# Second attention in sixteen phases of two heads, with the turned maxima joined to the queries by an identity product and a ScalarE copy

## The diff under test

- **Phases.** 16 phases m of one head pair and 512 queries (`phase`): group m // 4, pair m // 2 % 2, query half m % 2. A phase has 8 rounds of `first`, 16 `second` and 8 `values`. The counts of `first` (128) and `second` (256) products' rounds stay; `max` is done 16 times with four products each.
- **Order.** 128 equal periods plus 12 (`AHEAD`): in period q PE issues one `second`, one round of `first` (its pair now in the order 1, 0), the other `second`, one `values`, then the jobs of period q (`L2_JOBS`, keyed by period). `first` runs 12 periods ahead of `second`.
- **Values.** Two heads fill bank 7 by halves of the queries: four products of 256 columns instead of 512.
- **Maxima.** PE multiplies the query tile (fp32r) with an identity `identr` into one bank, then accumulates four products of `zmax` with the identity on top; ScalarE copies the bank back over the query tile (`qmax`). The eight transposes and the DVE add are gone.
- **Start.** Only two of the four projections of group 0 and none of its values stand ahead of the first round; the others are jobs of periods 2, 3 and 5.
- **Convolution.** Image 0: three taps on PE, six on DVE. Image 1: all nine on POOL, with its normalisation (`taps` under POOL), as one copy, eight scalar products and eight additions; `nproj` 2, in period 44, waits for their end (`x2b`).
- **POOL.** The blanking of groups 1 and 3 moves ahead, into the end of layer 0; `identr` is made there.
- **End.** The results lie per phase in `r_o`; `heads2` selects them by products over 64 rows and 256 columns.

```diff
-PE_TAPS = (1, 3, 4, 5, 7)
-DVE_TAPS = (0, 2, 6, 8)
+PE_TAPS = (1, 4, 7)
+DVE_TAPS = (0, 2, 3, 5, 6, 8)
...
+PH = 4 * NB
+PERIODS = 8 * PH
+AHEAD = 12
+L2_JOBS = {0: (("den", 4, 1), ("den", 5, 1)), 1: (("den", 6, 1), ("den", 7, 1)), 2: (("values", 0, 2),), 3: (("proj", 2, 1),), 5: (("proj", 3, 1),),
+           7: (("nproj", 1, 2),), 8: (("heads", 0, 2),), 10: (("gated", 0, 1),), 15: (("centre", 0, 2),), 16: (("centred", 0, 1),),
+           19: (("variance", 0, 2),), 44: (("nproj", 2, 2),), 47: (("values", 1, 2),), 60: (("nproj", 3, 2),)}
...
-                for e in range(2):
+                for e in (1, 0):
...
+            def l2_turn(m, bank):
+                b, pr, qh = phase(m)
+                if m == 0:
+                    pe.wait_ge(sem("identr"), 1)
+                mm(ps[:, bank, :], identr[:, :], stack(b)[:, 0, pr, tile(qh)], stop=False)
+                pe.wait_ge(sem("zmax"), m + 1)
+                for qt in range(4):
+                    o = TILE * (m % 2) + C * qt
+                    last = mm(ps[:, bank, C * qt:C * (qt + 1)], zmax[:, o:o + C], ident, start=False, stop=qt == 3)
                 last.then_inc(sem("s1_2"), 1)
...
                 elif kind == "nproj":
...
+                    elif i == 2:
+                        pe.wait_ge(sem("x2b"), 1)
...
+                for half in range(2):
+                    for e in range(2):
+                        o = 64 * half + 32 * e
+                        last = mm(ps[o:o + 32, 7, 0:256], value2(b // NG * NCH + c, HG * (b % NG) + 2 * pr + e),
+                                  pa2[:, (2 * j + e) % 12, 256 * half:256 * half + 256], start=c == 0, stop=c == NCH - 1)
...
+            for q in range(PERIODS + AHEAD + 2):
+                p = q - AHEAD
+                if 0 <= p < PERIODS:
+                    l2_second(2 * p)
+                if q < PERIODS:
+                    first = ends[q - 1] if q else 0
+                    l2_entry(first)
+                if 0 <= p < PERIODS:
+                    l2_second(2 * p + 1)
+                if p >= 2:
+                    l2_values(p - 2)
+                if q < PERIODS:
+                    for e in range(first + 1, ends[q]):
+                        l2_entry(e)
...
+                elif kind == "max":
+                    b, pr, qh = phase(i)
+                    act.wait_ge(sem("s1_2"), taken[e])
+                    nc.scalar.activation(stack(b)[:, 0, pr, tile(qh)], ps[:, bank, :], ACT.Copy).then_inc(sem("qmax"), 1)
...
-                elif kind == "max":
-                    b, qh = i // 2, i % 2
-                    dve.wait_ge(sem("s1_2"), taken[e])
-                    v.tensor_tensor(stack(b)[:, 0, :, tile(qh)], ps[:, bank:bank + 2, :], stack(b)[:, 0, :, tile(qh)].bitcast(F32), ALU.add).then_inc(sem("p1"), 1)
...
+            def taps():
+                dst = x2[:, TOK:T].rearrange("p (r c) -> p r c", c=W)
+                src = [pad[:, 1, i // 3:i // 3 + H, i % 3:i % 3 + W] for i in range(9)]
+                pool.wait_ge(sem("rs"), 4)
+                pool.wait_ge(sem("pad0"), 1)
+                g.tensor_tensor(t1b, t1b, sq1, ALU.mult).then_inc(sem("ng"), 2)
+                pool.wait_ge(sem("ng"), 4)
+                g.tensor_scalar(pad[:, 1, 1:1 + H, 1:1 + W], t1b.rearrange("p (r c) -> p r c", c=W), vv("lng0"), vv("lnb0"),
+                                ALU.mult, ALU.add).then_inc(sem("lnout"), 2)
+                pool.wait_ge(sem("lnout"), 4)
+                g.tensor_copy(dst, src[4]).then_inc(sem("tap1"), 1)
+                done = 1
+                for j, i in enumerate((0, 1, 2, 3, 5, 6, 7, 8)):
+                    w = tapped[:, TOK * (j % 2):TOK * (j % 2 + 1)].rearrange("p (r c) -> p r c", c=W)
+                    if j > 1:
+                        pool.wait_ge(sem("tap1"), 2 * j - 1)
+                    g.tensor_scalar(w, src[i], vv(f"kc{i}"), None, ALU.mult).then_inc(sem("tap1"), 1)
+                    pool.wait_ge(sem("tap1"), 2 * j + 2)
+                    g.tensor_tensor(dst, dst, w, ALU.add).then_inc(sem("x2b" if j == 7 else "tap1"), 1)
```

More of the change, by code:

```diff
@@ L185 @@
-LOOSE = ("den", "heads", "gated", "centre", "centred", "norm")
-def l2_order():
-    order = []
-    for n in range(2 * NB):
-        for r in range(16):
-            order.append(("first", n, r))
-            if n and r == 1:
-                order.append(("max", n - 1, 0))
-            if (n, r) in L2_JOBS:
-                kind, i, parts = L2_JOBS[n, r]
-                if n == 0:
-                    order.append((kind, i, parts - 1))
-                else:
-                    order += [(kind, i, k) for k in range(parts)]
-    order.append(("max", 2 * NB - 1, 0))
-    slot, done, at, c, p = [], [], {}, -1, 0
+PH = 4 * NB
@@ new lines, in phase @@
+def phase(m):
+    return m // 4, m // 2 % 2, m % 2
+def l2_order():
+    order, ends = [], []
+    for r in range(PERIODS):
+        order.append(("first", r, 0))
+        if r % 8 == 1 and r > 8:
+            order.append(("max", r // 8 - 1, 0))
+        for kind, i, parts in L2_JOBS.get(r, ()):
+            order += [(kind, i, k) for k in range(parts)]
+        if r == PERIODS - 1:
+            order.append(("max", PH - 1, 0))
+        ends.append(len(order))
+    slot, done, maxed, at, c, p, f = [], [], [], {}, -1, 0, 0
@@ L204, in l2_order @@
     for kind, i, k in order:
-        loose = kind in LOOSE or (kind, i) == ("nproj", 1)
-        c += kind in ("first", "max") or not (loose or k)
+        loose = (kind, i) in LOOSE
+        c += not (loose or k)
         p += kind in ("first", "max")
+        f += kind == "first"
         slot.append(-1 if loose else c)
         done.append(p)
+        maxed.append(f)
         at[kind, i, k] = len(slot) - 1
-    before = []
-    for n in range(2 * NB):
-        a = at["max", n, 0] + 1
-        b = at["max", n + 1, 0] + 1 if n + 1 < 2 * NB else a
-        before += [a + min((k + 1) * (b - a) // 28, b - a) for k in range(32)]
@@ L216, in l2_order @@
-    return order, slot, done, at, before
+    return order, slot, done, maxed, at, ends
 W3 = [("wq3", C), ("wk3", C), ("wv3", C), ("wo3", C), ("lkg", C), ("lkb", C), ("aw1", 2048), ("aw2", 512),
@@ L780, in l2_entry @@
                 bank = 2 * (slot[e] % 2)
[L781 removed]
+                if slot[e] >= 0 and k == 0:
                     slot_free(slot[e])
                 if kind == "first":
[L784 removed]
+                    l2_first(i, bank)
                 elif kind == "max":
```

392 lines of the change are left out of this document (186 added, 206 removed).

## The program it belongs to

```
y0 = LN(x + proj(neighbourhood attention 7x7 of x) * gate(x))        # layer 0
y1 = y0 + conv3x3(y0, depthwise, centre tap 0)                       # layer 1
q  = heads(y1 @ Wq + bq)             # layer 2: 8 heads of 16, 1024 queries per image
k, v = heads(reflect_pad(y1, 3) @ Wk + bk), heads(reflect_pad(y1, 3) @ Wv + bv)
y2 = gamma * softmax(q k^T) v + y1   # no scale; a key padded in counts again
y3 = AFNO + Galerkin attention + MLP block of y2                     # layer 3
```

## Where the time went without the edit

| | us |
|---|---|
| median of 3 runs (633.23, 636.14, 637.06) | 636.14 |
| the profiled execution, its own time | 632.34 |
| its span, first to last instruction | 630.4 |

### Its profile

One profiled execution on the slowest core, in us unless ns is written; L12 is line 12 of the kernel. 1 busy time (PEld: TensorE's weight loads), 2 busy tenths in 40 slices (PEclk: granted clock), 3 DMA queues, 4 the chain that ended last, 5 costly groups with the idle time before them and its releaser, 6 DMA issues.

```text
span 630.4 us, 9426 instructions
## 1 busy us (share of the span) xinstructions
PE 542.9 (86%) x3600; PEld 286.9 (46%) x3600; DVE 389.1 (62%) x706; ACT 355.0 (56%) x678; POOL 75.0 (12%) x67
## 2 busy tenths in 40 slices
PE   6889988898996898889898898988998997677997
PEld 2665655554442333224333333322464483553886
DVE  2455644366388547475977977810555655866986
ACT  3677777775250423666576676748865625305553
POOL 5000000031047900203000000000520000000000
PEclk9999999999997587999999999959999998769999
DMA  8600000000000500053200000001300000000000
GB/s 306 264 3 1 2 2 2 1 2 1 0 1 1 91 11 1 0 91 65 47 1 1 1 1 1 1 2 46 131 1 2 1 1 0 2 0 0 1 33 34
DMA packets 5517, 18.10 MB, mean 29 GB/s; under 512 B 1632, under 2 KB 1760, under 8 KB 5088
## 3 DMA queue, kind: packets, MB, share of 16 engines
q1 hardware_dynamic: 5472, 17.50, 9.6%
HBM read 11.72 MB, written 1.05 MB: 20 GB/s over the span
## 4 chain that ended last, share of the span: by engine, by line
PE 68%; DVE 16%; ACT 13%; issue 2%; DMA 1%; SPq 0%; ACTq 0%; DVEq 0%
PE ps L435 60%; DVE mx L1357 9%; PE ps L587 5%; ACT r_p L1245 3%; ACT r_p L1103 2%; ACT r_p L1095 2%; PE ps L775 1%; ACT r_p L1067 1%; ACT r_p L1069 1%; DVE r_p L1580 1%; DVE r_prt L1574 1%; DVE r_p L1392 1%; DVE r_prt L1584 1%; DVE r_o L1397 1%; ACT r_stk L1085 1%
## 5 line engine op out<-in xcount | busy, mean ns | idle before, releaser
L1245 ACT ACTIVATE r_p<-ps 128x512 f32<-128x512 f32 x256 | 135.2, 617 | 83.7 <-PE ps L435 83.3
L1357 DVE TENSOR_REDUCE mx<-ps 128x2 f32<-128x1024 f32 x128 | 150.5, 1218 | 50.8 <-PE ps L435 50.6
L435 PE MATMUL ps<-stkr 48*128 48x512 f32 (+1 forms) x384 | 96.1, 482 | 17.3 <-DVE mx L1357 11.7
L435 PE MATMUL ps<-r_p,r_v 128*32 128x512 f32 (+3 forms) x832 | 86.0, 508 | 2.1 <-ACT r_p L1245 2.1
L435 PEld LDWEIGHTS ps<-stkr 48*128 48x128 f32 (+1 forms) x384 | 43.2, 198 | 96.3 <-DVE mx L1357 36.8
L1445 DVE CUSTOM_DVE_ANT_0 r_p<-ps,r_tab 128x209 f32<-128x209 f32 (+1 forms) x128 | 44.9, 401 | 32.0 <-PE ps L435 32.0
L1095 ACT ACTIVATE r_p<-r_p,mx 128x209 f32<-128x209 f32 (+1 forms) x128 | 57.8, 483 | 3.0 <-DVE mx L1445 2.9
L1103 ACT ACTIVATE r_p<-ps 95x512 f32<-95x512 f32 (+2 forms) x48 | 28.5, 593 | 33.7 <-PE ps L587 33.7
L587 PE MATMUL ps<-cst,r_p 128*95 128x128 f32 (+2 forms) x320 | 44.8, 280 | 1.8 <-ACT r_p L1095 1.1
L587 PEld LDWEIGHTS ps<-cst,r_p 128*95 128x95 f32 (+2 forms) x320 | 36.3, 150 | 18.5 <-ACT r_p L1095 9.2
L1453 DVE COPY r_p<-ps 95x512 f32<-95x512 f32 (+1 forms) x32 | 22.0, 686 | 24.4 <-PE ps L587 24.4
(11 more groups left out here) (199 smaller groups left out, 799.2 us busy)
## 6 DMA issues: line engine op xcount, KB each, us to landing
r_tab<-in_tab SPq DMA_DIRECT2D x4, 836.0 KB, 13.9
r_tab<-in_w SPq DMA_DIRECT2D x1, 2688.0 KB, 10.4
stkr<-nhi SPq DMA_DIRECT2D x32, 64.0 KB, 2.3
cst<-in_cst SPq DMA_DIRECT2D x1, 1124.5 KB, 18.5
r_tab<-in_tab SPq DMA_DIRECT2D x2, 532.0 KB, 7.4
r_tab<-in_tab SPq DMA_DIRECT2D x1, 1064.0 KB, 10.1
xt<-in_xT SPq DMA_DIRECT2D x4, 256.0 KB, 7.3
stkr<-nlo SPq DMA_DIRECT2D x16, 64.0 KB, 2.3
```

Of the source, the lines that this page charges most:

```text
L435: return nc.tensor.matmul(out, lhsT, rhs, start=start, stop=stop, **kw)
L1245: nc.scalar.activation(pa2[:, u % 12, :], ps[:, l2_bank(u), :], ACT.Exp).then_inc(sem("exp2"), 1)
L1357: v.tensor_reduce(mx[:, o:o + 2], ps[:, bank:bank + 2, :], AXIS.X, ALU.max).then_inc(sem("p1"), 1)
```

## Timing with the edit

Change in run time: -3.1%.

The changed kernel takes 617.64 us (median of four runs, 615.77 to 626.87) against 636.60 for the kernel before in the same session: a ratio of 0.9692, 95% interval 0.9622 to 0.9761. It is faster by 2 to 4%; 620 was predicted. Run a second time beside later experiments, the same code took 622.52, with a ratio of 0.9819 (0.9764 to 0.9873): faster by 1 to 2%, and the two intervals do not meet. The ratios leave out executions more than 1.5% above the fastest of their kernel; the medians keep them. Executions of one kernel lie 4 to 19 us apart, and the stretches at the lower clock differ between them.

What follows compares the result with a forecast made beforehand. PE sets the pace in steady flow, DVE close behind. Stage terms ended the attention at 426 against 439.85, 14 us less: span 616.5, own time 618.4, plus half of 3.8, 620; range 590 to 645.

Steps and rivals of the forecast that it cites:

- Start: Layer 0's end to the first round of `first`: fewer projections ahead, first round at 171 against 175.44.
- Up to the first `second`: First round to first `second`: 28 us, between bounds of 21 and 31.5, so first `second` at 199 against 206.96.
- POOL's chain: Image 1's normalisation and taps, serial on POOL: 57 us, scalar products at 3.71, `x2b` at 274.
- the doubt that I set aside: POOL's price: DVE additions might have held POOL's 512-column product back; set aside because 128 columns showed the same slope.
- The other end of my range, the copy's price: Rival on POOL's chain: scalar products cost what a copy does, some 33 us, `x2b` at 250, time 592; chance 0.16.
- PE at `nproj 2`: Image 1's projection in the attention: PE arrives at 251.5 and waits 22 us for POOL's `x2b`.
- Steady flow: Repeating periods of the attention: 1.53 us each against 1.56, about 12.2 from `max` to `max`, almost no gain.
- The rival of the costly halves: `values` in steady flow: halves cost as much as the whole, 0.43 more a period, 659 us; chance 0.10.
- 10 + 3.5 in my sum: Behind the wait at `nproj` 2: 13.5 us at the lower clock, 3.5 for `nproj` 2, 10 for four slower periods.
- The joining: Maxima in steady flow: DVE's 1.22 addition goes, bringing nothing; the new `max` costs PE 1.35 per eight periods.
- Tail: End of the attention, twelve periods without `first`: 11.8 plus 2 us, where the old tail had 28.
- What follows: After the attention: the same products, costed at nothing.

Runs made afterwards that it cites:

- turned, start: Changed kernel with transposed maxima and DVE's addition, POOL's blanking of groups 1 and 3 later, gate in period 8 instead of 10: 617.43 us, 0.9710 of the kernel before.

## Afterwards

### Why the prediction came out right, and where its steps did not

The time was right to 2.4 us; the sum holds several errors that cancel. In the order of its steps, with the profiled execution:

- **Start.** Forecast: first round at 171. Measured: 176.72. The DVE taps cost what they should (6.57 for five). Missing were 4.0 us of layer 0, whose end came at 151.25 instead of 147.22 with a clock of 0.60 around 115 (in the profiles of the other kernels, with the same code, it lay between 147.6 and 156.2), and 2.4 from POOL's blanking, for which the sum has no term.
- **Up to the first `second`.** Forecast 28, measured 25.7; 28.6 where the clock fell there (the runs with 34.9 behind the projection). Right.
- **POOL's chain.** Forecast 217 to 274, measured 225.56 to 272.95. The price of a scalar product, 3.71 drawn out in a straight line from two sizes of the earlier trace rows, was wrong: 2.85. The line was not at fault but one of its points: the 1934 ns are the mean of 1.64 and 2.23, and in other runs the first of these two instructions takes 1.56 (rows at the end). From 0.60 at 128 columns over 1.56 at 512 a line gives 2.84 at 1024. So the doubt that I set aside, that DVE's additions held POOL back at 512, was right, and the one size of 128 could show no slope against it. The other end of my range, the copy's price, was further off. The estimate of 0.9 us, worked out from the Trainium skill's "GPSIMD Engine Reference" (Elementwise, side-by-side cycle accounting), does not fit it; only the product with two scalars, 1.20, comes near that. I had 18 us from the first `second` to the chain; it was 23.2.
- **PE at `nproj 2`.** This is the step that failed: "PE reaches `nproj` 2 at 199 + 32 x 1.53 + 3.5 = 251.5 and stands there for 22 us". From the first `second` it needs not 52.5 us but 66.0 in the second profile (200.95 to 266.94), and 73.2, with 22 of them at half clock, in the first. Without POOL's taps it is 59.3. Of the 6.7 between, 3.8 are waits before a `max` (4.7 in three against 0.9 in one), where POOL holds DVE; the rest goes with a longer stretch at the lower clock between 202 and 219, which lies ahead of POOL's chain and is not its doing. The other 7 are mostly waits at the centring and what of that stretch both have; I had left them out. I had let POOL's chain touch the others only through `x2b`. The sum still came out because `nproj 2` can't begin before POOL's last tap: in the second profile PE stands for it, in the first PE, at half clock, comes 2.6 us behind it. That it comes so close is luck.
- **Steady flow.** Forecast 12.2 a phase, measured 11.79: a period is 1.24 (241.74 to 242.98 and on), `values` of 256 columns take 0.57 as priced, the regular pairs 0.67 instead of 0.77. The rival of the costly halves is out. B is 147.7 where I had 152. No low clock followed `nproj 2` in this profile (10 + 3.5 in my sum, against 4 x 1.53 and 1.99: 5.4 less), the shorter phases are 4 less, and by difference 5 more went into what I had not counted: 3.6 are waits of PE (at `nproj 2` and 3, the last `max` and in the tail), the rest is not traced.
- **The joining.** I said that the vanished DVE addition brings nothing, which holds, and put 1.35 for the new `max` into the period; I did not ask what the old way would cost in the new phases. It is 6 us over the attention: this part of the change loses.
- **Tail.** Forecast 14, measured 16.0 from the last `max` on. **What follows** was costed at nothing and moved by 0.2 (190.55 to 190.8; 195.2 in the second profile).

The errors against the forecast, in us: first round 5.7 late, first `second` 2.3 of it made up, the chain's start 5.2 later still, its length 9.6 less, so `x2b` 1.0 early; PE 2.6 behind it; 4.3 less from there to the denominators; 0.3 more behind them. That is 2.5 below the forecast span of 616.5.

Where the gain comes from: `nproj 2` to the denominators is steady flow that used to take 1.56 a round and now takes 11.79 / 8 = 1.47, and the tail fell from 28 to 16. Against a kernel without the taps of image 1 the convolution on POOL gives 11 us of this back, and the joining 6. What decides, behind a given wait, whether the clock falls and for how long was not settled: a wait of 2.41 us was passed at full clock in the second profile of the changed kernel, and one of 1.72 was followed by more than 30 us at half clock. Within the attention most falls came in or shortly behind a wait of PE of over a microsecond; one, at 227 in the first profile, came behind three of 0.3 to 0.5.

### What to carry to other kernels

A helper engine that takes work over is not free just because it is idle: POOL's additions hold DVE's small SBUF operations until they end, so a 0.17 us step on the path of TensorE became 2.3, and POOL's blanking held DVE's normalisations. When two things end level (here POOL's last tap and TensorE's arrival), hastening one of them meets the other (in the run "turned, start" TensorE stood 12.0 us for POOL's last tap); an upper bound, with the whole work left out, tells first what there is to gain. A price read from a row in which another engine held the instruction carries that hold into the forecast: look at what ran beside it, and take the shortest of several. And a change in several parts should be taken apart even when it wins: of this one the phases pay, and the joining of the maxima costs 6 us.
